# Expert W halves around the hw transposes, and x2 block moves in four groups

### What does this kernel compute?

```python
y = layernorm(x)
i = silu(y @ Wi) * sigmoid(-(y @ Wf));  a = sigmoid(y @ Wf)
o = scan(a, i)                        # o[t] = a[t] * o[t-1] + i[t], along tokens
o = o * rsqrt(mean(o * o) + eps) * g_norm_weight * silu(y @ Wg)
x = x + o @ Wo
x2 = layernorm(x)
w = top2_softmax(x2 @ gate_w.T) * 16              # 8 experts, 2 picked
hw = (x2 @ A.T) * w                               # 8 * 16 = 128 columns
x = x + x2 @ W.T + hw @ B
```

### What does the change do?

In the expert stage the W halves of tiles 0 and 1 go ahead of the transposes of hw, and that of tile 2 behind them; tile 2 now takes its low-rank product in two column ranges like tiles 0 and 1. On ScalarE the sixteen moves of each half block of x2 go in four groups of four: before the sigmoid of i, behind it, behind the sigmoid of g, and behind the square of o.

```diff
@@ -410,17 +410,16 @@
                 act.wait_ge(s_xnT, NK * (b.j - 1) + k + 1)
                 nc.scalar.activation(xnT_h[:, k, :], xT[:, k, :], ACT.Copy).then_inc(s_t1hi, 1)
 
-            def x2_moves(b, i, groups):
+            def x2_moves(b, i, q):
 
 
                 act.wait_ge(s_x2sq, NT * (b.j - 1) + (i + 1) * NT // 2)
-                for q in groups:
-                    for r in range(NSQ):
-                        src = xn[q * SQ:(q + 1) * SQ, i * NT // 2:(i + 1) * NT // 2, :].rearrange(
-                            "p n (k r t) -> p k r n t", r=NSQ, t=SQ)[:, :, r]
-                        dst = moved[i][r * SQ:(r + 1) * SQ].rearrange(
-                            "p k (n q t) -> p k n q t", q=NSQ, t=SQ)[:, :, :, q]
-                        nc.scalar.activation(dst, src, ACT.Copy).then_inc(s_x2mv, 1)
+                for r in range(NSQ):
+                    src = xn[q * SQ:(q + 1) * SQ, i * NT // 2:(i + 1) * NT // 2, :].rearrange(
+                        "p n (k r t) -> p k r n t", r=NSQ, t=SQ)[:, :, r]
+                    dst = moved[i][r * SQ:(r + 1) * SQ].rearrange(
+                        "p k (n q t) -> p k n q t", q=NSQ, t=SQ)[:, :, :, q]
+                    nc.scalar.activation(dst, src, ACT.Copy).then_inc(s_x2mv, 1)
 
             def x2_hi(b, i):
                 act.wait_ge(s_x2mv, MOVES * (b.j - 1) + (i + 1) * MOVES // 2)
@@ -502,10 +501,10 @@
                     if prev is None and c > 0:
                         split_weights((G_FFN0, G_WO, G_FFN1)[c - 1])
                     if moves and c < 2:
-                        x2_moves(prev, c, (0, 1))
+                        x2_moves(prev, c, 0)
                     put(now, c)
-                    if moves and c == 0:
-                        x2_moves(prev, c, (2, 3))
+                    if moves and c < 2:
+                        x2_moves(prev, c, 1)
                     if prev is None and c == 0:
                         split_weights(G3)
                     if prev is None and c == 3:
@@ -513,8 +512,8 @@
                     output_gate(now, c)
                     if prev is not None and c == 3:
                         hw_hi(prev)
-                    if moves and c == 1:
-                        x2_moves(prev, c, (2, 3))
+                    if moves and c < 2:
+                        x2_moves(prev, c, 2)
                     if is_block(prev, 0) and c == 1:
                         t2_hi(prev, 2)
                         t2_hi(prev, 3)
@@ -522,6 +521,8 @@
                     if is_block(prev, 0) and c == 0:
                         t2_hi(prev, 0)
                         t2_hi(prev, 1)
+                    if moves and c < 2:
+                        x2_moves(prev, c, 3)
                     og_hi(now, c)
                     if moves and c < 2:
                         x2_hi(prev, c)
@@ -917,17 +918,16 @@
 
             def expert_second(b):
 
-
                 for n in range(2):
                     pe.wait_ge(s_x1w, NT * b.j + n + 2)
                     w_half(bank_e2(n), n, True)
+                lora_transposes(b)
+                w_half(bank_e2(2), 2, True)
                 pe.wait_ge(s_hwlo, b.j + 1)
-                for n in range(2):
+                for n in range(3):
                     w_then_lora(bank_e2(n), n)
-                for n in range(2, NT):
-
-                    lora(bank_e2(n), n, slice(0, D), True, False)
-                    w_half(bank_e2(n), n, False).then_inc(s_e2, 1)
+                lora(bank_e2(NT - 1), NT - 1, slice(0, D), True, False)
+                w_half(bank_e2(NT - 1), NT - 1, False).then_inc(s_e2, 1)
 
             def rms_sums(b):
 
@@ -990,7 +990,6 @@
                 projection(now, 3, QI)
                 projection(now, 3, QG)
                 if prev is not None:
-                    lora_transposes(prev)
                     expert_second(prev)
                 if prev is None:
                     first_attention_out(now)
```

### What does the profiler show before the change?

The page is one execution under the profiler, slowest core; times in us unless marked ns, Lnnn a source line. Parts: engine busy times, 40 slices in busy tenths (PEclk is TensorE's granted clock), DMA queues, the critical chain, the costliest instruction groups (busy, mean ns, idle before and its releaser), DMA issues.

```text
span 554.3 us, 7449 instructions
## 1 busy us (share of the span) xinstructions
PE 523.1 (94%) x2598; PEld 444.0 (80%) x2598; DVE 444.6 (80%) x872; ACT 245.7 (44%) x504; POOL 102.5 (18%) x103
## 2 busy tenths in 40 slices
PE   8988799999997999989999899998999999999997
PEld 7867588898786987878879788788887888878887
DVE  7798999897489975899758997689866898577573
ACT  5643234322953239532594317923079321973020
POOL 3085520312003120031100321031200402000110
PEclk9998899999998999999999999998999999999999
DMA  7911040122101231012401024010140110000202
GB/s 265 330 51 39 0 152 2 40 76 91 61 3 38 77 111 42 1 39 76 151 0 38 0 76 151 0 38 27 50 153 0 39 45 32 2 0 2 76 2 76
DMA packets 15644, 33.96 MB, mean 61 GB/s; under 512 B 1664, under 2 KB 1664, under 8 KB 15488
## 3 DMA queue, kind: packets, MB, share of 16 engines
q1 hardware_dynamic: 15616, 33.61, 17.0%
HBM read 25.18 MB, written 8.42 MB: 61 GB/s over the span
## 4 chain that ended last, share of the span: by engine, by line
issue 48%; PE 29%; DVE 10%; POOL 7%; ACT 4%; DMA 1%; SPq 0%; POOLq 0%; DVEq 0%; ACTq 0%
PE psum_m L839 4%; PE psum_m L840 4%; PE psum_m L841 4%; POOL xT L351 4%; POOL rstd L388 2%; PE psum_f L839 1%; DVE o L610 1%; PE psum_i L839 1%; PE psum_i L841 1%; PE psum_f L841 1%; PE psum_i L840 1%; PE psum_f L840 1%; DVE value L605 1%; PE psum_t L839 1%; PE psum_t L840 1%
## 5 line engine op out<-in xcount | busy, mean ns | idle before, releaser
L839 PE MATMUL psum_i<-xnT_h,wproj_h 128*128 128x512 f32 x128 | 51.9, 405 | 10.9 <-DVE value L600 10.9
L839 PE MATMUL psum_m<-wffn_h,x2T_h 128*128 128x324 f32 x188 | 60.2, 320 | 0.0
L840 PE MATMUL psum_m<-wffn_l,x2T_h 128*128 128x324 f32 x188 | 59.4, 316 | 0.0
L841 PE MATMUL psum_m<-wffn_h,x2T_l 128*128 128x324 f32 x188 | 59.3, 315 | 0.0
L600 DVE TENSOR_TENSOR value<-psum_i,value 128x512 f32<-128x512 f32 x32 | 22.0, 688 | 43.3 <-ACT value L446 43.3
L839 PE MATMUL psum_f<-xnT_h,wproj_h 128*128 128x512 f32 (+1 forms) x132 | 51.5, 390 | 0.0
L840 PE MATMUL psum_i<-xnT_l,wproj_h 128*128 128x512 f32 x128 | 51.2, 400 | 0.0
L841 PE MATMUL psum_i<-xnT_h,wproj_l 128*128 128x512 f32 x128 | 51.2, 400 | 0.0
L841 PE MATMUL psum_f<-xnT_h,wproj_l 128*128 128x512 f32 (+1 forms) x132 | 51.2, 388 | 0.0
L840 PE MATMUL psum_f<-xnT_l,wproj_h 128*128 128x512 f32 (+1 forms) x132 | 51.1, 387 | 0.0
L839 PE MATMUL psum_g<-xnT_h,wproj_h 128*128 128x512 f32 x128 | 50.9, 397 | 0.0
(11 more groups left out here) (174 smaller groups left out, 1294.1 us busy)
## 6 DMA issues: line engine op xcount, KB each, us to landing
x_seq<-in_x SPq DMA_DIRECT2D x7, 1024.0 KB, 5.3
xT<-in_xT SPq DMA_DIRECT2D x7, 1024.0 KB, 7.6
out<-outb SPq DMA_DIRECT2D x28, 256.0 KB, 2.0
stats_bc<-stats_row SPq DMA_DIRECT2D x7, 512.0 KB, 3.6
xn<-in_wffn SPq DMA_DIRECT2D x2, 648.0 KB, 5.0
x_seq<-in_x SPq DMA_DIRECT2D x4, 256.0 KB, 3.8
x<-in_wo SPq DMA_DIRECT2D x1, 1024.0 KB, 6.1
out<-x SPq DMA_DIRECT2D x4, 256.0 KB, 2.0
```

What stands on the lines that cost most here:

```text
L839: nc.tensor.matmul(dst, lh, rh, start=start and t == 0, stop=False)
L840: nc.tensor.matmul(dst, lh, rl, start=False, stop=False)
L841: last = nc.tensor.matmul(dst, ll, rh, start=False, stop=stop and t == len(terms) - 1)
```

### How long did it take before?

| | before |
|---|---|
| device time, median of 3 runs | 559.64 us (558.13 to 560.25) |
| span of the profiled execution | 554.3 us |
| TensorE (PE) busy | 523.1 us, 94% |
| VectorE (DVE) busy | 444.6 us, 80% |
| ScalarE (ACT) busy | 245.7 us, 44% |
| GpSimd (POOL) busy | 102.5 us, 18% |
| mean granted TensorE clock | 0.988 of full speed |

### Did it help?

Run time went down by 1.3%.

The changed kernel takes 551.99 us (median of 4 runs, 549.31 to 553.76), the kernel before 559.54 us (4 runs, 558.13 to 560.25). The ratio is 0.987, 95% interval 0.9829 to 0.9911. The profiled execution of after took 553.07 us with a span of 551.2 us; the span of before was 554.3 us, so these two executions lie only 3.1 us apart, less than the medians; the mean granted clock of TensorE was 0.988 in both.

What follows compares the result with a forecast made beforehand. The prediction took a loop through three engines, with VectorE's chain soon binding, as the bound, though TensorE was 94% busy. About 7 us from six steps plus 1 us at the edges gave 559.6 to 551.5 us, range 546.5 to 556.5.

Steps and rivals of the forecast that it cites:

- its sum: Whole kernel: about 7 us from six steps with moves plus 1 us from two edge steps, 8 us in all.
- The two waits: TensorE's waits in the whole profile: 10.9 us for the input's SiLU and 10.0 us for the weighted hidden tile hw.
- Each of the six steps with moves gains 1.2 us: Steps with block moves: at most 0.87 us before VectorE's chain binds, and net 0.4 us on ScalarE; together about 1.2 us.
- VectorE's chain: VectorE's work without a real pause from x2_lo at 292.94 us to the second output sum's end at 320.30 us.
- ScalarE wins a net 0.4 us: ScalarE, in steps with moves: its hole closes but sigmoids must wait for their projections, leaving a net 0.4 us.
- The first expert step and the last: First has no moves; last has no next block to normalise on VectorE, freeing more wait; about 1 us together.
- the 0.82 us hole: The one pause in ScalarE's nearly unbroken work from a block's first sigmoid to x2's second half; expected to close.
- the way to a slower kernel: VectorE waits at hw's subtraction: chain 0.5 us longer in seven steps, 563 us if ScalarE wins nothing; slower by over 0.5%: 0.04.

### Why the time came out as predicted, and mostly not by the predicted path

The main cause: in the kernel before, TensorE stood 1.65 to 2.9 us in each middle step (steps 2 to 6 of 0 to 7), waiting for the weighted hidden tile hw. With some of those pauses its clock fell to half for between 3 and 4 us, which held that step's attention output (o @ Wo) back by 1.4 to 1.6 us. The change puts two W halves into the pause, and the half clock was gone from these steps. With useless matmuls in the pause of the kernel before, and nothing else changed, the kernel took 554.07 instead of 558.67 us. That is 4.6 us, where the whole change gained 7.5 us against the four runs of the kernel before that belong to it, and 6.7 us against these 18. With the expert part of the change alone the kernel took 553.24 us, with the block moves alone 558.68 us.

- *The time*: forecast 551.5 us in 546.5 to 556.5, measured 551.99 us. The number held and its sum did not: that it came so close is in good part luck, as the half clock, which the sum did not have, made up for terms that came out smaller or not at all.
- *The two waits hang in one round through ScalarE, VectorE and TensorE, so they are not simply given back*: right. TensorE lost 17.5 us of these waits and got 12.8 us of new ones, for the output sums and the low part of hw. The moves alone show it best: they removed the wait for the input's SiLU in steps 2 to 7 and raised the wait for hw from 10.0 to 17.7 us.
- *Each of the six steps with moves gains 1.2 us, 7 us in all, up to 0.87 us of it because the attention output is no longer held by TensorE's late expert stage, before VectorE's chain binds*: the size failed, the path held. The attention output now starts 0.15 us behind VectorE's second output sum (322.24 against 321.41 + 0.68 us) instead of 0.87 us, in each of steps 2 to 6, and VectorE's way to that sum binds. This is worth 0.72 us a step. Steps 2 to 6 without half clock went from 66.06 us (mean of three) to 65.71 us (mean of five), only 0.35 us each, since VectorE's way from x2_lo, the low part of the transposed x2, to that sum took 27.60 to 27.92 us, and 27.36 to 27.49 us in those three. The change did not bring that: with the useless matmuls alone it took 27.60 to 27.96 us. Against that kernel (66.39 us, mean of five) the gain is 0.68 us a step. It is 1.2 us by neither.
- *ScalarE wins a net 0.4 us*: it won nothing. In step 5, from the first sigmoid to x2_lo, it took 23.46 us before and 23.46 us after. In the first half of x2 the 0.82 us hole closed, but the sigmoid of g now waits 0.44 us. In the second half there was no hole, and the sigmoid of i and the square, now followed by a move, take 0.62 and 0.65 us to the next start, where they took 0.50 and 0.54 us with a wide activation behind them.
- *The first expert step and the last give 1 us together*: the trace has +1.47 us in step 1 (64.30 to 65.77) and -1.37 us from step 7 to the end, so nothing. Neither step had a wait for hw to be freed, as all five of the kernel before lie in steps 2 to 6. In step 1 hw was done 2.4 us before TensorE came to its transposes, so the two W halves ahead of them only made them 3.55 us later, and VectorE stood at the subtraction for the low part of hw for 3.87 us. This is what had been put up as the way to a slower kernel; it came true there and in step 7, and in the middle steps not. The shorter end goes with the moves: 83.1 and 83.4 us in the two kernels that have them, 84.8 and 85.0 us in before and in the expert part alone. In step 7 the way from x2_lo to the attention output took 26.4 us before, 26.6 us with the expert part alone, 24.9 us with the moves alone and 25.1 us with both.
- *What the sum left out*: the half clock, although in the profile of before the clock fell within one of the pauses that it counted (2.87 us). In the two profiled executions this was 2.9 of the 6.1 us won in steps 2 to 6. The timed runs of the kernel before, with a median clock of 0.982 against 0.988 in its profile, had more of it to win. Slower starts took some back: after reached its first sigmoid 1.86 us later, with half clock from about 9 to 12.4 us, and lost 1.05 us more in step 0. That is why the spans lie only 3.1 us apart.

The rows that show the stall at the subtraction, from the timeline of DVE, of step 1 before and then of steps 1 and 7 after:

```profile
111.24 0.69 DVE L668 TENSOR_TENSOR hwT_l<-psum_t,hwT_h 128x512 fp32r<-128x512 f32 x1 [0.35 <-ACT hwT_h L485]
```

```profile
117.66 0.69 DVE L669 TENSOR_TENSOR hwT_l<-psum_t,hwT_h 128x512 fp32r<-128x512 f32 x1 [3.87 <-ACT hwT_h L484]
...
510.23 0.69 DVE L669 TENSOR_TENSOR hwT_l<-psum_t,hwT_h 128x512 fp32r<-128x512 f32 x1 [3.87 <-ACT hwT_h L484]
```

TensorE: Matmul & The Clock Gate, in the Trainium skill (Part 1, What's actually happening), says that the array's clock has two levels and goes by how busy the array has been of late; the traces agree, with 0.50 and 1.00 as the levels and the low one only in or just behind pauses of TensorE.

Open: whether the moves add to the whole time once the expert part is in. With both parts the kernel took 551.99 us, with the expert part alone 553.24 us, but the intervals of the two ratios overlap and they were timed in different batches. The end, 1.6 us shorter in the trace (85.0 to 83.4 us), is what speaks for it.

### What carries over to other kernels?

A wait of a matmul engine that hangs in a round through other engines costs less by itself than it lasts (here 0.72 us a step for about 3 us of waits), but half clock can go with it (here 1.4 to 1.6 us more): look at the granted clock in and behind each pause before you price it. Filling the pause with real work that is ready, or even with useless matmuls, kept the clock here. Compare several executions by their step lengths, because such stretches fall in some steps and executions and not in others.

### What did the runs show of the hardware?

Half clock did not come with each pause for hw: of the five of 1.65 to 2.87 us in the kernel before two had it, of the five of 3.38 to 3.71 us with the moves alone four. The pauses of 0.24 to 0.61 us that useless matmuls left had none, nor had the pauses of after in the middle steps, 1.00 us and, 6.5 us later, 1.3 us.

A tiny instruction of VectorE can take eight times its time. The subtraction of a 128x4 tile had these durations in after (ns, least, median, most):

```profile
L644 DVE TENSOR_TENSOR gap<-top x8: 144/390/1222, 106.0 to 538.3; 128x4 f32<-128x4 f32 x8
```

The long one ran while GpSimd was subtracting; timeline of after, all engines:

```profile
306.32 5.11 POOL L351 TENSOR_TENSOR xT<-xT,stats_bc 128x512 f32<-128x512 f32 x4 [6.31 <-DMA stats_bc<-stats_row]
...
307.66 1.22 DVE L644 TENSOR_TENSOR gap<-top 128x4 f32<-128x4 f32 x1
```

One subtraction of GpSimd takes about 1.3 us (5.11 us for four). In steps 1 to 6 of all five profiles VectorE's small one ended 0.02 to 0.06 us after one of GpSimd's (30 cases). In step 7 and for the last block, where GpSimd was not at work, it took 0.14 to 0.15 us (10 cases).

The Trainium skill, SBUF — State Buffer, Who interferes with whom, says that a VectorE instruction with two SBUF inputs contends with a GpSimd instruction that reads SBUF. The times above agree with that, but no run here took GpSimd's work away, so it is not shown as the cause.
